# Reordering the end of a feed-forward stage: two normalisations per block, and the projections beside them

## The edit

For blocks 0 to 3 both normalisations are brought forward, and the first one of blocks 4 to 7 put later; x's normalised blocks get four buffers instead of two. TensorE makes all eight down products, then transposes and context projections in turn, then the q projections with the other transposes. GpSimd adds bo to all eight blocks of x after its last rstd. ScalarE and VectorE get the order that goes with it.

```diff
--- before.py
+++ after.py
@@ -338,8 +338,8 @@
         def xn_buf(n, b):
 
 
-            if n.bufs == 2:
-                return relu[:, b % 2, :]
+            if n is N[2]:
+                return (relu, h_f)[b // 2 % 2][:, b % 2, :]
             if n is N[0]:
                 return prob[:, b // 2 % 2, b % 2 * HID:(b % 2 + 1) * HID]
             return vT[:, b % 4 * HID:(b % 4 + 1) * HID]
@@ -370,7 +370,7 @@
 
         N = [NormSems(sem, "ln0", 4, ()),
              NormSems(sem, "ln1", 4, [L0.last_bank["x", b] for b in range(6)] + [2, 3]),
-             NormSems(sem, "ln2", 2, ()),
+             NormSems(sem, "ln2", 4, ()),
              NormSems(sem, "ln3", 4, [L1.last_bank["x", b] for b in range(NB)])]
         NA = NormSems(sem, "ln_acc", NB, ())
         f0 = Ffn0Sems(sem, "f0")
@@ -747,7 +747,7 @@
                           (o_hi[:, k * HID:(k + 1) * HID], o_lo[:, k * HID:(k + 1) * HID]))
                          for k in range(2)]).then_inc(f0.down, 1)
 
-            def mlp_half(hf, norm=None):
+            def mlp_half(hf):
 
                 pe.wait_ge(q_lo_done, hf + (UP + 1))
                 for u in range(8):
@@ -765,25 +765,29 @@
                             [((h_hi[:, m, b * P:(b + 1) * P], h_lo[:, m, b * P:(b + 1) * P]),
                               (o_hi[:, m * HID:(m + 1) * HID], o_lo[:, m * HID:(m + 1) * HID]))
                              for m in range(4)]).then_inc(f0.down, 1)
-                    if norm is not None and b >= 4:
-                        transpose_x(norm, b - 4, (norm.lo, b - 5) if b >= 6 else (f0.route, 1))
-                    if norm is not None and b % 2 == 1:
-
-                        project(L1, S1, 0, "kv", b // 2, (f0.relu, 16))
+
+            def transpose_pair(n, b):
+
+                for c in (b, b + 1):
+                    transpose_x(n, c, (n.lo, c - 1) if c >= 2 else (f0.route, 1))
 
             pe.wait_ge(f0.lin_lo, 8)
             mlp_half(0)
-            mlp_half(1, N[2])
-
-
-
+            mlp_half(1)
+
+
+
+            transpose_pair(N[2], 0)
+            project(L1, S1, 0, "kv", 0, (f0.relu, 16))
+            transpose_pair(N[2], 2)
+            for u in range(1, 4):
+                project(L1, S1, 0, "kv", u, (f0.relu, 16))
             pe.wait_ge(N[2].lo, 4)
-            for u in range(2):
-                project(L1, S1, 0, "q", u, evac_of(L1, S1, "kv", u))
-                transpose_x(N[2], 4 + u, (N[2].lo, 3 + u))
+            project(L1, S1, 0, "q", 0, evac_of(L1, S1, "kv", 0))
+            transpose_pair(N[2], 4)
+            project(L1, S1, 0, "q", 1, evac_of(L1, S1, "kv", 1))
+            transpose_pair(N[2], 6)
             project(L1, S1, 0, "q", 2, evac_of(L1, S1, "kv", 2))
-            transpose_x(N[2], 6, (N[2].lo, 5))
-            transpose_x(N[2], 7, (N[2].lo, 6))
             project(L1, S1, 0, "q", 3, evac_of(L1, S1, "kv", 3))
             drained(N[2])
             attention(L1, S1, N[3])
@@ -1053,25 +1057,36 @@
             split_hi(q_hi, q_raw, 0, 2048, P, q_loaded, f0.up, L1.q0, 16).then_inc(q_hi_done, 1)
 
 
-            for j in range(NB):
-                if j >= 4:
-                    norm_hi(N[2], j - 4)
-                if j >= 3:
-                    normalise_x(N[2], j - 3, x[:, j - 3, :])
-                if j == NB - 1:
-                    act.wait_ge(f0.down, 3 * NB)
-                    evacuate(L1, S1, 0, ("kv", 0))
-                normalise_x(NA, j, acc[:, j, :], acc[:, j, :])
+            def normalise_acc(b):
+                normalise_x(NA, b, acc[:, b, :], acc[:, b, :])
+
+            for b in range(3):
+                normalise_acc(b)
+            normalise_x(N[2], 0, x[:, 0, :])
+            normalise_acc(3)
+            for b in range(1, 4):
+                normalise_x(N[2], b, x[:, b, :])
+            normalise_acc(4)
+            norm_hi(N[2], 0)
+            norm_hi(N[2], 1)
+            act.wait_ge(f0.down, 3 * NB)
+            evacuate(L1, S1, 0, ("kv", 0))
+            norm_hi(N[2], 2)
+            norm_hi(N[2], 3)
+            normalise_acc(5)
+            normalise_acc(6)
+            evacuate(L1, S1, 0, ("kv", 2))
+            normalise_x(N[2], 4, x[:, 4, :])
+            normalise_acc(7)
             normalise_x(N[2], 5, x[:, 5, :])
-            evacuate(L1, S1, 0, ("kv", 2))
             norm_hi(N[2], 4)
-            normalise_x(N[2], 6, x[:, 6, :])
             norm_hi(N[2], 5)
             evacuate(L1, S1, 0, ("q", 0))
+            normalise_x(N[2], 6, x[:, 6, :])
             normalise_x(N[2], 7, x[:, 7, :])
-            evacuate(L1, S1, 0, ("q", 2))
             norm_hi(N[2], 6)
             norm_hi(N[2], 7)
+            evacuate(L1, S1, 0, ("q", 2))
             attention(L1, S1, N[3], KT * ZH, 2048, 1024, 2048)
             normalise_x(N[3], NB - 1, x[:, NB - 1, :])
             norm_hi(N[3], 6)
@@ -1190,22 +1205,34 @@
             split_lo(o_lo, o_raw, o_hi, 2048, P, o_hi_done, o_lo_done, DOWN + 1)
             mlp_half(1)
             split_lo(q_lo, q_raw, q_hi, 2048, P, q_hi_done, q_lo_done, L1.q0)
+
+            def scale_acc(b):
+                pool.wait_ge(NA.xn, b + 1)
+                pool.tensor_tensor(acc[:, b, :], acc[:, b, :], gamma[:, :], ALU.mult).then_inc(f0.scaled, 1)
+
+            rstd_of(NA, 0)
+            rstd_of(NA, 1)
+            scale_acc(0)
+            rstd_of(NA, 2)
+            scale_acc(1)
+            rstd_of(N[2], 0)
+            scale_acc(2)
+            rstd_of(NA, 3)
+            rstd_of(N[2], 1)
+            scale_acc(3)
+            rstd_of(N[2], 2)
+            rstd_of(N[2], 3)
+            rstd_of(NA, 4)
+            scale_acc(4)
+            for b in range(5, NB):
+                rstd_of(NA, b)
+                scale_acc(b)
+                rstd_of(N[2], b - 1)
+            rstd_of(N[2], NB - 1)
             pool.wait_ge(bo_loaded, 16)
-            for j in range(NB + 4):
-                if j < NB:
-                    rstd_of(NA, j)
-                if 1 <= j < NB + 1:
-
-                    b = j - 1
-                    pool.wait_ge(NA.xn, b + 1)
-                    pool.tensor_tensor(acc[:, b, :], acc[:, b, :], gamma[:, :], ALU.mult).then_inc(f0.scaled, 1)
-                if 2 <= j < NB + 2:
-                    rstd_of(N[2], j - 2)
-                if j >= 4:
-
-                    b = j - 4
-                    pool.wait_ge(N[2].xn, b + 1)
-                    pool.tensor_tensor(x[:, b, :], x[:, b, :], bo_bc[:, :], ALU.add).then_inc(bo_added, 1)
+            for b in range(NB):
+                pool.wait_ge(N[2].xn, b + 1)
+                pool.tensor_tensor(x[:, b, :], x[:, b, :], bo_bc[:, :], ALU.add).then_inc(bo_added, 1)
 
             attention(L1, S1, N[3], KT * ZH, 2048, 1024, 2048)
             for b in range(4, NB):
@@ -1454,30 +1481,65 @@
                 statistics(N[2], x, b)
 
 
-            for j in range(NB):
-                add_down(1, j)
-                if j >= 3:
-                    shift(N[2], j - 3)
-                dve.wait_ge(f0.added, 2 * NB + j + 1)
-                statistics(NA, acc, j)
-                if j >= 2:
-                    add_norm(j - 2)
-                shift(NA, j)
-                if j >= 4:
-                    norm_lo(N[2], j - 4)
-                if j >= 2:
-                    statistics_x(j - 2)
+            def add_and_measure(b):
+
+                add_down(1, b)
+                measure(b)
+
+            def measure(b):
+                dve.wait_ge(f0.added, 2 * NB + b + 1)
+                statistics(NA, acc, b)
+
+            add_and_measure(0)
+            shift(NA, 0)
+            add_and_measure(1)
+            shift(NA, 1)
+            add_and_measure(2)
+            add_norm(0)
+            shift(NA, 2)
+            statistics_x(0)
+            add_down(1, 3)
+            shift(N[2], 0)
+            measure(3)
+            add_norm(1)
+            shift(NA, 3)
+            statistics_x(1)
+            for b in (2, 3):
+                add_down(1, b + 2)
+                shift(N[2], b - 1)
+                add_norm(b)
+                statistics_x(b)
+            add_down(1, 6)
+            shift(N[2], 3)
+            measure(4)
+            shift(NA, 4)
+            add_down(1, 7)
+            norm_lo(N[2], 0)
+            norm_lo(N[2], 1)
+            measure(5)
+            add_norm(4)
+            shift(NA, 5)
+            norm_lo(N[2], 2)
+            norm_lo(N[2], 3)
+            statistics_x(4)
+            evacuate(L1, S1, 0, ("kv", 1))
+            measure(6)
+            add_norm(5)
+            shift(NA, 6)
+            statistics_x(5)
+            shift(N[2], 4)
+            measure(7)
+            add_norm(6)
+            shift(NA, 7)
+            statistics_x(6)
             shift(N[2], 5)
-            evacuate(L1, S1, 0, ("kv", 1))
-            add_norm(6)
-            statistics_x(6)
             evacuate(L1, S1, 0, ("kv", 3))
             add_norm(7)
+            statistics_x(7)
             shift(N[2], 6)
-            statistics_x(7)
             norm_lo(N[2], 4)
```

(2 more changed lines are left out.)

## The program it belongs to

```python
# FFN0: its result is normalised again, and added to x
h = relu(xn @ up_w) ** 2                   # xn = layernorm(x), 1024 wide
shared_out = h @ down_w
return _layernorm(shared_out + routed_out, ln_gamma, ln_beta)
...
x = x + _L0_ffn_ref(...)
# L1: 32 query heads of 128, 8 key heads; q from x, keys and values from the context
q = (_layernorm(x) @ Wq + bq)
k_, v_ = split(ctx_4096 @ Wkv + bkv)
x = x + softmax(q k_ / sqrt(128)) v_ @ Wo + bo
```

## Where the time went without the edit

| | |
|---|---|
| median of 3 runs | 1198.13 us (1197.75 to 1199.1) |
| the profiled execution's own time | 1199.13 us |
| its span | 1197.0 us |
| PE busy in the span | 1150.0 us (96%) |
| DVE, ACT, POOL busy | 559.0, 508.2, 371.2 us |

### Its profile

The page is one execution under the profiler, slowest core; times in us unless marked ns, Lnnn a source line. Parts: engine busy times, 40 slices in busy tenths (PEclk is TensorE's granted clock), DMA queues, the critical chain, the costliest instruction groups (busy, mean ns, idle before and its releaser), DMA issues.

```text
span 1197.0 us, 15330 instructions
## 1 busy us (share of the span) xinstructions
PE 1150.0 (96%) x5574; PEld 913.0 (76%) x5574; DVE 559.0 (47%) x1013; ACT 508.2 (42%) x1382; POOL 371.2 (31%) x250
## 2 busy tenths in 40 slices
PE   6999999999999999996999999999999999999997
PEld 4777777777777768874788888888888888888774
DVE  5364356347247753258552533425234252433665
ACT  5464256247247624133451624526254352533530
POOL 3142034025024255455440512405033150322440
PEclk9999999999999999999999999999999999999998
DMA  7010001000000031210010100101001020100001
GB/s 257 1 41 27 1 26 39 0 26 26 0 19 1 1 117 60 88 36 1 32 57 1 53 35 35 53 0 54 34 35 53 0 88 0 38 35 1 1 16 71
DMA packets 10420, 43.55 MB, mean 36 GB/s; under 512 B 1332, under 2 KB 1588, under 8 KB 7700
## 3 DMA queue, kind: packets, MB, share of 16 engines
q1 hardware_dynamic: 10388, 43.12, 10.3%
HBM read 41.02 MB, written 2.10 MB: 36 GB/s over the span
## 4 chain that ended last, share of the span: by engine, by line
PE 85%; DVE 7%; ACT 4%; issue 2%; POOL 2%; DMA 0%; DVEq 0%; SPq 0%; ACTq 0%
PE work L444 15%; PE work L446 15%; PE work L445 15%; PE work L505 7%; PE yb L444 5%; PE yb L446 4%; PE yb L445 4%; PE pt L515 3%; PE ov L446 3%; PE ov L444 3%; PE ov L445 3%; PE pt L446 3%; PE pt L445 3%; PE pt L444 3%; ACT prob L932 1%
## 5 line engine op out<-in xcount | busy, mean ns | idle before, releaser
L1110 POOL TENSOR_TENSOR prob<-prob,exp_rcp 128x512 f32<-128x512 f32 (+1 forms) x96 | 127.3, 1326 | 626.9 <-DVE exp_rcp L1289 626.9
L444 PE MATMUL work<-xT_hi,q_hi 128*128 128x512 f32 (+1 forms) x448 | 181.5, 405 | 6.4 <-DVE xT_lo L1374 6.4
L932 ACT ACTIVATE prob<-work,neg_max 128x128 f32<-128x128 f32 (+1 forms) x384 | 149.2, 407 | 74.3 <-DVE neg_max L1312 73.0
L446 PE MATMUL work<-xT_hi,q_lo 128*128 128x512 f32 (+1 forms) x448 | 177.9, 397 | 0.0
L445 PE MATMUL work<-xT_lo,q_hi 128*128 128x512 f32 (+1 forms) x448 | 177.7, 397 | 0.0
L505 PE MATMUL work<-kT,qT 128*128 128x128 f32 (+1 forms) x768 | 128.2, 310 | 1.1 <-DVE qT L1226 0.9
L505 PEld LDWEIGHTS work<-kT,qT 128*128 128x128 f32 (+1 forms) x768 | 114.1, 191 | 14.4 <-issue 1.7
L884 ACT ACTIVATE pT_hi<-pt 128x512 fp32r<-128x512 f32 x128 | 73.8, 603 | 109.3 <-PE pt L515 109.2
L1342 DVE TENSOR_TENSOR oT_lo<-ov,oT_hi 32x128 fp32r<-32x128 f32 (+2 forms) x160 | 67.3, 421 | 102.8 <-ACT oT_hi L890 101.5
L444 PE MATMUL yb<-o_hi,oT_hi 128*128 128x512 f32 x224 | 94.0, 420 | 10.3 <-DVE oT_lo L1342 10.3
L444 PEld LDWEIGHTS work<-xT_hi,q_hi 128*128 128x128 f32 (+1 forms) x448 | 81.4, 182 | 28.3 <-DVE xT_lo L1374 6.8
(11 more groups left out here) (187 smaller groups left out, 2102.3 us busy)
## 6 DMA issues: line engine op xcount, KB each, us to landing
q_raw<-in_l_q SPq DMA_DIRECT2D x8, 1024.0 KB, 4.8
o_raw<-in_l_o SPq DMA_DIRECT2D x8, 1024.0 KB, 4.7
kv_raw<-in_l_kv SPq DMA_DIRECT2D x8, 515.0 KB, 3.3
q_raw<-in_l_q SPq DMA_DIRECT2D x4, 768.0 KB, 4.2
o_raw<-in_l_o SPq DMA_DIRECT2D x4, 768.0 KB, 4.2
qT<-in_ctxT SPq DMA_DIRECT2D x4, 512.0 KB, 7.0
x<-in_x SPq DMA_DIRECT2D x2, 1024.0 KB, 11.5
q_raw<-in_up SPq DMA_DIRECT2D x2, 1024.0 KB, 6.7
```

Source lines behind the costliest of these rows:

```text
L444: pe.matmul(dst, l_hi, r_hi, start=first and k == 0, stop=False)
L446: mm = pe.matmul(dst, l_lo, r_hi, start=False, stop=last and k == n - 1)
L932: e = act.activation(prob[:, i % 2, g * L.keys:(g + 1) * L.keys], s[:, g, :], ACT.Exp, bias=neg_max[:, i % 2, g:g + 1], accum_out=exp_sum[ ...
L1110: pool.tensor_tensor(p, p, exp_rcp[:, b % 2, :].unsqueeze(2).broadcast_to([P, G, L.keys]), ALU.mult)\
```

## Expected

Bound: the VectorE, GpSimd and ScalarE normalisation chain. Its 4.3 us gain leaves about 1.5 us after the second q projection, plus roughly 0.6 us from earlier last transposes: 2.1 us, giving 1196.0 us, range 1193.3 to 1198.8 us.

## Measured

The edit hardly moved the run time (-0.42%).

The kernel after the change takes 1193.16 us (median of 5 runs, 1192.57 to 1193.52), the kernel before beside it 1197.99 us (5 runs, 1197.34 to 1199.1): 4.83 us less, ratio 0.9958, 95% interval 0.9944 to 0.9973.

A forecast was written before the change was run, and what follows sets the result against it.

The forecast's parts named there:

- what is the bound: At the end of FFN0: the chain through VectorE, GpSimd and ScalarE giving two normalisations to each of eight blocks, not TensorE.
- Its own proof, TensorE's waits: End of FFN0: TensorE waits 6.4 us at one stroke for block 4 of L1's normalised x, 5.6 us more for others.
- the gain on VectorE's chain: Up to the last normalised block: some 7 us off VectorE, block ready at about 573.4 instead of 577.7 us, 4.3 us gained.
- about seven long shifts: VectorE from 526.6 us on: about seven shifts of 1.25 us instead of 0.16 us, where about fourteen were.
- waits for rstd: On VectorE: some 2 to 3 us of the 7 us taken off go back as waits for rstd that nothing fills.
- the price of the second q projection: Behind the last transposes: two q projections instead of one, about 2.8 us each, leave about 1.5 of 4.3 us.
- attention passes the gain on unchanged: After L1's first scores: attention, full on TensorE, passes the 2.1 us on unchanged.
- The feared fall of the clock: Gaps between down products or before the last q projections slow two projections to about 5.1 us each; time about 1200.6 us.

## Review

### Why the prediction was right in its mechanism and wrong in its size

**The main cause of the measured outcome.** VectorE's chain of two normalisations for each of eight blocks set when TensorE could go on, and in it 13 of 16 tiny shifts (128x1, 0.16 us by themselves) took 1.2 us or more, because GpSimd started a bo sum (the bias bo added to a block of x) or a gamma product of 1.3 us just before them. After the change 4 do, and one more takes 0.71 us. VectorE's busy time between the last down products and L1's first scores fell from 51.6 to 42.2 us with the same 94 instructions, and the first scores came 5.4 us earlier. That it is the length of GpSimd's operation was shown by cutting only the bo sums of the old kernel to one column (the other 511 are left out), all waits in place: the six shifts beside them fell to 0.16 us, the seven others stayed at 1.2 us, and the time fell by 4.4 us. With only the gamma products cut so, the seven fell to 0.16 us, the six stayed, and the time fell by 7.7 us. In both, VectorE waited as long as before for rstd (one over the standard deviation, which GpSimd computes). Most of the gain is the bo sums' new place: moved behind the last rstd with all else as it was, they gave 3.9 us, and the changed kernel with them put back between the rstds kept 1.5 of its 4.8 us.

**Right: what is the bound.** The prediction took VectorE's chain for it. Its own proof, TensorE's waits, was only half of the reading. In the kernel before TensorE stood still for 6.4 us until `xT_lo` of block 3 was there, but from then on (565.75 us) it worked with no wait up to 0.94 us before the first scores, and the last normalised block came just in time for its transposes (577.70 us, the eight transposes of blocks 6 and 7 from 577.58 us). TensorE and the chain to the last block were level. In these rows of the kernel before, from the windows view, the first q projection runs at half the clock, on that path:

```profile
565.70:571.00 5.30, 5.25 (x12) 4.02 (x13) 4.54 (x7) 1.63 (x3) 3.04 (x3) 0.50 0.00 0
571.00:582.30 11.30, 10.42 (x53) 8.32 (x51) 8.95 (x16) 5.07 (x8) 6.63 (x6) 0.99 0.00 1
```

With the bo sums moved alone this showed: the chain was 4.2 us shorter, but TensorE, again at half the clock in its first q projection, let through only 3.4 us. The full change brings block 3's `xT_lo` to 554.8 us and the other projections around it, and the clock is 1.00 there, so that TensorE could follow the chain.

**Wrong: the gain on VectorE's chain.** This is the step that failed. The prediction said that about seven long shifts would be left, that this takes some 7 us off VectorE, that 2 to 3 us of it go back as waits for rstd, and that the last block is ready 4.3 us earlier. Measured: 4 long shifts left (and one of 0.71 us), and 7.9 us less from the first shift to the last normalised block (43.1 us in place of 51.1 us). Of this way the windows view shows, before and after:

```profile
526.63:577.70 51.07, 38.66 (x166) 29.85 (x165) 45.68 (x85) 17.88 (x25) 29.50 (x30) 0.93 0.06 21
525.94:569.07 43.13, 37.12 (x160) 28.46 (x160) 36.58 (x85) 17.83 (x26) 22.08 (x25) 0.96 0.07 25
```

VectorE's busy time fell by 9.1 us (45.68 to 36.58 us) where 7 us were forecast, and its idle time rose by 1.2 us (5.4 to 6.6 us) where 2 to 3 us were. The prediction put that down to waits for rstd, but these did not grow: 8.5 us in all before and 8.1 us after. What came in addition is 0.8 us for `xT_hi` and two waits for a gamma product (0.7 us together). The prediction does not say at which places it counted its seven long shifts, so which of them it had wrong stays open. What the run shows is how narrowly some stayed short: the shifts of x's blocks 4 and 5 started at 559.62 and 563.19 us, 0.01 us ahead of a gamma product, and took 0.15 us. They stayed short in the traces of the two variants of the change as well (bo sums put back between the rstds, context projections put back between the down products), so it was not the chance of one run. But where 0.01 us decides, a walk cannot count a hold, and the range should have allowed for all of them going well.

**Right: the price of the second q projection.** The prediction gave back 2.2 us net (2.8 us less 0.6 us) for having two q projections instead of one behind the last transposes. Measured: from the last normalised block to the scores 7.25 us against 4.65 us, 2.6 us more. And attention passes the gain on unchanged: 614.65 and 614.68 us from the first scores to the end.

**The feared fall of the clock came, but at a place where it cost nothing.** The prediction named as its strongest way to a loss that waits of TensorE let the granted clock fall, and that the last q projections then run slowly. The clock did fall in the gaps between down products: the product that starts at 535.53 us ran at a mean of 0.62 for 4.5 us. But the next one still waited 0.52 us for VectorE, and VectorE waited for none of these products, so it was off the path. Before the last q projections TensorE waited 0.99 us, and from 556 to 576 us the clock was 1.00. In the kernel after, waits of 2.0, 0.6 and 2.0 us one after another came ahead of the fall; in the kernel before, the 6.4 us wait came ahead of the projection at half the clock. This last agrees with the Trainium skill, page "TensorE: Matmul & The Clock Gate", section "HAM oscillation — how this bites in real kernels", by which a long wait between bursts of matmuls brings the slow clock back, so that the next burst starts slowly.

**The page that bears on the hold.** The Trainium skill, page "SBUF — State Buffer", section "Who interferes with whom", says that a VectorE instruction with two inputs in SBUF contends with a GpSimd instruction that reads SBUF, that the one that starts first holds the shared pair for its whole length, and that one with at most one SBUF input, outside the two-port modes, does not contend. The traces agree: the shift reads two SBUF operands and ends with GpSimd's operation (1.24 us long beside 1.29 us; beside one cut to 0.19 us it takes only its own 0.16 us), while the statistics over 128x512, with one input, took 0.69 us (at 554.73 us) in the midst of a gamma product (554.54 to 555.82 us).

### What to carry to other kernels

A tiny VectorE operation with two SBUF inputs, issued right after a GpSimd result that it waits for, cost in this kernel as much as the next thing in GpSimd's queue, where that could start at once: look there for a 128x1 row that takes over 1 us. Put GpSimd's long operations that nobody waits for behind the chain, and let the one that follows a short result be one that still has to wait for what the shift starts. When TensorE waits for a chain, look also at how long it works without a wait after that: the chain can shorten by more than the end does.

### What was not expected of the hardware

The hold works in both directions. GpSimd's own rstd (128x1) took 0.55 us alone and 0.94 us where VectorE had just started a two-input sum over 128x512 of 0.69 us, in the kernel after (timeline of VectorE and GpSimd):

```profile
531.40 0.69 DVE L1477 TENSOR_TENSOR x<-x,acc 128x512 f32<-128x512 f32 x1
531.55 0.94 POOL L1165 TENSOR_TENSOR rstd<-var_eps,minus_half 128x1 f32<-128x1 f32 x1 [1.83 <-DVE var_eps L1384]
...
534.70 0.69 DVE L1465 TENSOR_TENSOR acc<-acc,ov 128x512 f32<-128x512 f32 x1
534.85 0.55 POOL L1165 TENSOR_TENSOR rstd<-var_eps,minus_half 128x1 f32<-128x1 f32 x1 [1.11 <-DVE var_eps L1384]
```

Beside the sum whose second operand lies in PSUM (`ov`) rstd kept its 0.55 us. So each x sum that VectorE issues between the variance and the shift costs 0.4 us of the chain to that shift.
